# A three-layer interaction network: two chunks of a plain group in two rounded parts, and new orders at both ends

**Profile.** One profiled execution on the slowest core, in us unless ns is written; L12 is line 12 of the kernel. 1 busy time (PEld: TensorE's weight loads), 2 busy tenths in 40 slices (PEclk: granted clock), 3 DMA queues, 4 the chain that ended last, 5 costly groups with the idle time before them and its releaser, 6 DMA issues.

```text
span 1794.2 us, 18303 instructions
## 1 busy us (share of the span) xinstructions
PE 1763.8 (98%) x6532; PEld 1233.3 (69%) x6532; DVE 1675.3 (93%) x915; ACT 1216.6 (68%) x1090; POOL 1463.1 (82%) x322
## 2 busy tenths in 40 slices
PE   5999999999999999999999999999999999999998
PEld 3667767776776677677677767766776776777675
DVE  5999999999999999999999999999999999999995
ACT  3676776677667767767766776677677677667763
POOL 2788888888888888888888888888888888888885
PEclk8999999999999999999999999999999999999999
DMA  6333333323324323333333233243233332332310
GB/s 237 133 116 104 133 95 125 132 87 134 132 80 138 126 88 132 115 106 132 93 128 132 86 135 131 80 138 126 90 132 111 109 132 91 130 133 85 135 27 21
DMA packets 54171, 205.82 MB, mean 115 GB/s; under 512 B 10688, under 2 KB 11584, under 8 KB 45632
## 3 DMA queue, kind: packets, MB, share of 16 engines
q1 hardware_dynamic: 54080, 204.65, 34.3%
HBM read 153.75 MB, written 0.52 MB: 86 GB/s over the span
## 4 chain that ended last, share of the span: by engine, by line
PE 98%; DMA 1%; DVE 0%; ACT 0%; SPq 0%; issue 0%; ACTq 0%; DVEq 0%
PE ACC L483 25%; PE ACC L490 23%; PE ACC L492 23%; PE ACC L499 23%; PE ACC L505 3%; DMA X<-in_xrows 1%; DVE ZS L265 0%; ACT ZH L398 0%; DVE ZL L281 0%; ACT HP L382 0%; SPq L165 0%; ACT R L410 0%; ACT H L415 0%; DVE S L295 0%; ACT R L419 0%
## 5 line engine op out<-in xcount | busy, mean ns | idle before, releaser
L356 POOL TENSOR_TENSOR ZL<-ZS,ZH 128x2048 fp32r<-128x2048 f32 x318 | 1462.9, 4619 | 322.7 <-ACT ZH L398 320.6
L265 DVE TENSOR_TENSOR ZS<-HP,X 128x2048 f32<-128x2048 f32 x448 | 1011.5, 2281 | 93.2 <-PE ACC L483 76.7
L398 ACT ACTIVATE ZH<-ZS 128x2048 fp32r<-128x2048 f32 x318 | 606.0, 1906 | 21.7 <-DVE ZS L265 20.1
L490 PE MATMUL ACC<-ZH,WL 128*128 128x512 f32 x1536 | 474.6, 431 | 10.1 <-ACT ZH L398 10.1
L382 ACT ACTIVATE HP<-H 128x512 f32<-128x512 f32 x256 | 153.9, 601 | 475.1 <-DVE ZS L265 465.9
L483 PE MATMUL ACC<-ZS,WF 128*128 128x512 f32 x1024 | 460.2, 592 | 0.0
L499 PE MATMUL ACC<-ZL,WH 128*128 128x512 f32 x1536 | 421.2, 396 | 3.1 <-DVE ZL L281 3.1
L492 PE MATMUL ACC<-ZH,WH 128*128 128x512 f32 x1536 | 422.4, 397 | 0.0
L490 PEld LDWEIGHTS ACC<-ZH,WL 128*128 128x128 f32 x1536 | 290.3, 189 | 131.2 <-issue 71.5
L499 PEld LDWEIGHTS ACC<-ZL,WH 128*128 128x128 f32 x1536 | 288.4, 188 | 74.5 <-DVE ZL L281 4.0
L492 PEld LDWEIGHTS ACC<-ZH,WH 128*128 128x128 f32 x1536 | 289.7, 189 | 70.7
(11 more groups left out here) (31 smaller groups left out, 384.7 us busy)
## 6 DMA issues: line engine op xcount, KB each, us to landing
X<-in_xrows SPq DMA_DIRECT2D x62, 2048.0 KB, 7.6
H<-H SPq DMA_DIRECT2D x256, 128.0 KB, 2.3
XD<-in_xdup SPq DMA_DIRECT2D x64, 256.0 KB, 2.9
H<-H SPq DMA_DIRECT2D x256, 64.0 KB, 2.0
X<-in_xrows SPq DMA_DIRECT2D x4, 1024.0 KB, 8.2
X<-in_w SPq DMA_DIRECT2D x7, 256.0 KB, 10.0
WF<-in_w SPq DMA_DIRECT2D x2, 256.0 KB, 11.6
out<-X SPq DMA_DIRECT2D x3, 128.0 KB, 1.8
```

The source lines that it names most:

```text
L265: nc.vector.tensor_tensor(ZS[:, m % PSLOTS, :, :], h, x, ALU.mult).then_inc(done, 1)
L356: nc.gpsimd.tensor_tensor(ZL[:, n % LSLOTS, :, :], ZS[:, m % PSLOTS, :, :], ZH[:, n % HSLOTS, :, :], ALU.subtract).then_inc(low_by_pool, 1)
L398: nc.scalar.activation(ZH[:, n % HSLOTS, :, :], src, ACT.Copy).then_inc(high_ready, 1)
L490: nc.tensor.matmul(acc, wl[:, c, :], ZH[:, n % HSLOTS, c, :], start=(first and c == 0), stop=False)
```

**Starting point.**

| what | value |
|---|---|
| median of 3 runs | 1797.07 us (1795.3 to 1797.59) |
| profiled execution: own time, span | 1795.95 us, 1794.2 us |
| busy share of the span: TensorE, VectorE, ScalarE, GpSimd | 98%, 93%, 68%, 82% |
| 1000 to 1100 us, busy: TensorE, VectorE, ScalarE, GpSimd | 100.00, 94.94, 70.35, 83.91 us |
| 0 to 50 us, busy: TensorE, VectorE, ScalarE, GpSimd | 27.48, 29.17, 19.60, 9.31 us |
| 1740 to 1794.2 us, busy: TensorE, VectorE, ScalarE, GpSimd | 47.23, 34.45, 22.02, 30.35 us |
| granted TensorE clock: 0 to 50, 50 to 100, 1000 to 1100, 1740 to 1794.2 us | 0.89, 0.94, 1.00, 0.93 |

**Computes.**

```python
h = x0                                   # 512 x 32 x 64
for i in range(3):
    Wk = Ws[i].reshape(128, H, 32)       # H is 32, then 64, 64
    xk = relu(einsum('bhd,bmd,ohm->bod', h, x0, Wk) + bs[i])
    if i != 2:
        outs.append(xk[:, :64]); h = xk[:, 64:]
    else:
        outs.append(xk)
return concatenate([o.sum(axis=-1) for o in outs], axis=1)   # 512 x 256
```

**Patch.** In layer 2 (index 1) group 2 becomes "mixed": its first two chunks stay plain, the other two go through ScalarE, GpSimd and the three products of parts. Layer 3 keeps its plain group. The weights are put in a new order in memory, so that one slice of them is split and the rest is plain. At the start TensorE multiplies zeros (`R3`) four times ahead of the first tile and four times ahead of the first layer 2; the hidden half of tile 0 is spread from ScalarE's queue; in iteration 1 the subtraction of group 0 comes one product earlier. ScalarE's ReLU of layer 2 moves from the end of an iteration to the next one, behind its first rounding; in the last iteration the second copy and the first rounding of layer 3 come ahead of the ReLU of the tile before.

```diff
+PARTS = {1: 2, 2: 0}
+WARM = 4
-    return ("vector", "pool", "plain", "pool")[q]
+    return ("vector", "pool", "mixed" if PARTS[layer] else "plain", "pool")[q]
+def parts(i, layer, q):
+    k = kind(i, layer, q)
+    return slice(G, G) if k == "plain" else slice(G - PARTS[layer], G) if k == "mixed" else slice(0, G)
+def spread_by_act(t):
+    return t == 0
...
         @block.vector    # in the loop over i
                     product(i, 1, 1)
+                    if i == 1:
+                        low(i, 1, 0)
                     product(i, 1, 2)
                 if 0 <= i - 1 <= TILES:
                     sum12(i - 1)
                 if live(i - 1):
-                    low(i, 1, 0)
+                    if i > 1:
+                        low(i, 1, 0)
                     product(i, 1, 3)
...
         @block.gpsimd
+            nc.gpsimd.memset(R3[:, :], 0.0).then_inc(blank, 1)
             for g in POOL_NO:
...
-                nc.gpsimd.tensor_tensor(ZL[:, n % LSLOTS, :, :], ZS[:, m % PSLOTS, :, :], ZH[:, n % HSLOTS, :, :],
+                c = parts(*g)
+                nc.gpsimd.tensor_tensor(ZL[:, n % LSLOTS, c, :], ZS[:, m % PSLOTS, c, :], ZH[:, n % HSLOTS, c, :],
                                         ALU.subtract).then_inc(low_by_pool, 1)
...
         @block.scalar    # relu(t, layer) of layers 1 and 2, behind the ReLU of the hidden half
+                if spread_by_act(t):
+                    spread_hidden(act, t, layer)
...
         @block.scalar    # in the loop over i
                 if live(i):
                     high(i, 0, 0)
+                if live(i - 2):
+                    relu(i - 2, 1)
                 if live(i - 1):
                     high(i, 1, 0)
                 if live(i - 2):
                     copy_operand(i, 2, 0)
                 if live(i - 1):
                     high(i, 1, 1)
+                if i == TILES + 1:
+                    copy_operand(i, 2, 1)
+                    high(i, 2, 0)
                 if live(i - 3):
                     relu(i - 3, 2)
-                if live(i - 2):
+                if live(i - 1):
+                    high(i, 1, 2)
+                if live(i - 2) and i <= TILES:
                     copy_operand(i, 2, 1)
...
-                if live(i - 2):
+                if live(i - 2) and i <= TILES:
                     high(i, 2, 0)
...
                 if live(i - 2):
+                    high(i, 2, 2)
                     high(i, 2, 3)
-                if live(i - 1):
-                    relu(i - 1, 1)
...
         @block.tensor
+            def keep_warm(acc, count):
+                for _ in range(count):
+                    nc.tensor.matmul(acc, R3[:, 0:OUT], R3[:, :], start=True, stop=True)
+            pe.wait_ge(blank, 1)
+            keep_warm(ACC[0][:, :], WARM)
             for i in range(TILES + 2):
...
+                    acc = wait_bank(i, layer)
+                    if i == 1:
+                        keep_warm(acc, WARM)
                     if i == layer:
                         pe.wait_ge(wf_loaded[layer - 1], 16)
                         pe.wait_ge(w_low, layer)
-                    acc = wait_bank(i, layer)
...
-                if q == PLAIN:
-                    plain(g, acc, WF[:, layer - 1, :, :], False)
-                else:
-                    k = SPLIT.index(q)
-                    wh, wl = WH[:, layer - 1, k, :, :], WL[:, layer - 1, k, :, :]
+                if kind(*g) in ("plain", "mixed"):
+                    plain(g, acc, WF[layer], range(parts(*g).start), False)
+                if kind(*g) != "plain":
+                    k = ORDER[layer].index(G * q + parts(*g).start)
+                    wh, wl = WH[layer][:, k:k + G, :], WL[layer][:, k:k + G, :]
                     split_high(g, acc, wh, wl, q == 0)
                     split_low(g, acc, wh, q == Q - 1)
```

More of the change, by code:

```diff
@@ L17 @@
 Q = 4
-SPLIT = (0, 1, 3)
-NS = len(SPLIT)
-PLAIN = 2
+MIXED = 2
+PARTS = {1: 2, 2: 0}
 HEADS = 2
+WARM = 4
 XSLOTS, PSLOTS, HSLOTS, LSLOTS = 4, 4, 4, 3
@@ L46, in kind, with chunk_order @@
         return "plain" if i < HEADS else "pool"
-    return ("vector", "pool", "plain", "pool")[q]
+    return ("vector", "pool", "mixed" if PARTS[layer] else "plain", "pool")[q]
+def parts(i, layer, q):
+    k = kind(i, layer, q)
+    return slice(G, G) if k == "plain" else slice(G - PARTS[layer], G) if k == "mixed" else slice(0, G)
+def chunk_order(layer):
+    whole = [G * MIXED + c for c in range(G - PARTS[layer])]
+    return [c for c in range(G * Q) if c not in whole] + whole
+ORDER = {layer: chunk_order(layer) for layer in (1, 2)}
+NP = {layer: G * (Q - 1) + PARTS[layer] for layer in (1, 2)}
+def spread_by_act(t):
+    return t == 0
 GROUPS = [(i, layer, q) for i in range(TILES + 2) for layer in range(3) if live(i - layer)
@@ L56, in numbered @@
     return {g: n for n, g in enumerate(g for g in GROUPS if kind(*g) in kinds)}
-POOL_NO, VECTOR_NO, PLAIN_NO = numbered("pool"), numbered("vector"), numbered("plain")
-SPLIT_NO, SLOT_NO = numbered("pool", "vector"), numbered("pool", "plain")
+POOL_NO, VECTOR_NO, PLAIN_NO = numbered("pool", "mixed"), numbered("vector"), numbered("plain", "mixed")
+SPLIT_NO, SLOT_NO = numbered("pool", "vector", "mixed"), numbered("pool", "plain", "mixed")
 SPLITS, SLOTTED = list(SPLIT_NO), list(SLOT_NO)
@@ L85, in cin_kernel @@
         W1H, W1L = sb("W1H", [128, G, OUT], f32r), sb("W1L", [128, G, OUT], f32r)
-        WF = sb("WF", [128, 2, G, OUT])
-        WH = sb("WH", [128, 2, NS, G, OUT], f32r)
-        WL = sb("WL", [128, 2, NS, G, OUT], f32r)
+        WF = {n: sb(f"WF{n}", [128, G * Q - NP[n], OUT]) for n in (1, 2)}
+        WH = {n: sb(f"WH{n}", [128, NP[n], OUT], f32r) for n in (1, 2)}
+        WL = {n: sb(f"WL{n}", [128, NP[n], OUT], f32r) for n in (1, 2)}
         bias_sb = sb("bias_sb", [128, 3])
@@ L105, in cin_kernel @@
         W1T = X[:, 2, 1, :].rearrange("p (g o) -> p g o", g=G)
-        WS = X[:, 3, :, :].rearrange("p (w n) (g o) -> p w n g o", w=2, g=G)
+        staged = X[:, 3, :, :].rearrange("p j (g o) -> p (j g) o", g=G)
+        WS = {1: staged[:, 0:NP[1], :], 2: staged[:, NP[1]:NP[1] + NP[2], :]}
         OUTS = X[:, 0, 0:2, :].rearrange("p a (b c) -> p (a b) c", b=2)
@@ L119, in cin_kernel @@
         w_high, w_low = sem("w_high"), sem("w_low")
-        cleared = sem("cleared")
+        cleared, blank = sem("cleared"), sem("blank")
         x_head = [sem(f"x_head{n}") for n in range(HEADS)]
@@ L127, in cin_kernel @@
         narrow_ready, narrow_used = sem("narrow_ready"), sem("narrow_used")
-        plain_ready, plain_used = sem("plain_ready"), sem("plain_used")
-        pool_ready, vector_ready = sem("pool_ready"), sem("vector_ready")
+        product_ready, vector_ready = sem("product_ready"), sem("vector_ready")
+        plain_used = sem("plain_used")
         high_ready, high_used = sem("high_ready"), sem("high_used")
@@ L140, in wait_low, with spread_hidden @@
         def wait_low(engine, g):
-            if kind(*g) == "pool":
+            if kind(*g) == "vector":
+                engine.wait_ge(low_by_dve, VECTOR_NO[g] + 1)
+            else:
                 engine.wait_ge(low_by_pool, POOL_NO[g] + 1)
-            else:
-                engine.wait_ge(low_by_dve, VECTOR_NO[g] + 1)
         def wait_relu(engine, i, layer):
             engine.wait_ge(relu_done[layer], i - layer + 1)
+        def spread_hidden(engine, t, layer):
+            engine.wait_ge(hidden_done[layer], t + 1)
+            lay0, lay1 = H[layer][:, 0, :], H[layer][:, 1, :]
+            src = HID if layer == 0 else 0
+            rows = lay0[src:src + HID, :]
+            engine.dma_start(lay0[HID - src:2 * HID - src, :], rows).then_inc(lay0_loaded[layer], 16)
+            engine.dma_start(lay1[BLK:BLK + HID, :], rows).then_inc(lay1_loaded[layer], 16)
+            engine.dma_start(lay1[0:BLK, :], rows[BLK:HID, :]).then_inc(lay1_loaded[layer], 16)
+            engine.dma_start(lay1[128 - BLK:128, :], rows[0:BLK, :]).then_inc(lay1_loaded[layer], 16)
         @block.sync
@@ L167, in load_weights @@
             def load_weights(w, wd):
[L168 to L180, removed]
+                n = NP[w + 1]
+                sp.dma_start(WS[w + 1], wd[:, 0:n, :]).then_inc(ws_loaded[w], 16)
+                sp.dma_start(WF[w + 1][:, :, :], wd[:, n:G * Q, :]).then_inc(wf_loaded[w], 16)
             load_xd(0)
@@ L204, in _ @@
                     if t >= XSLOTS:
-                        sp.wait_ge(pool_ready, POOL_NO[t - XSLOTS + 2, 2, Q - 1] + 1)
+                        sp.wait_ge(product_ready, SLOT_NO[t - XSLOTS + 2, 2, Q - 1] + 1)
                     load_x(t)
-                if live(i):
-                    spread_hidden(i, 0)
-                if live(i - 1):
-                    spread_hidden(i - 1, 1)
+                if live(i) and not spread_by_act(i):
+                    spread_hidden(sp, i, 0)
+                if live(i - 1) and not spread_by_act(i - 1):
+                    spread_hidden(sp, i - 1, 1)
```

(62 more changed lines are left out.)

**Effect.** Change in run time: -1.3%.

The changed kernel took 1773.56 us (median of 4 runs, 1773.11 to 1774.01) against 1797.33 us before: a ratio of 0.9868, 95% interval 0.9854 to 0.9882, or 23.8 us less. That lies inside the predicted range, but 6.6 us above the predicted 1767 us.

What follows compares the result with a forecast made beforehand. The prediction took TensorE, busy 100 of 100 us in the steady stretch, as the bound. Savings of 19 + 8 + 3.5, about 30 us, off 1797.33 us led to 1767 us, range 1757 to 1782 us.

Steps and rivals of the forecast that it cites:

- the start: First tiles: zeros, the shorter wait for ScalarE, the earlier subtraction and the second queue together save 8 us.
- the middle: Steady stretch: two chunks of layer 2 changed over save 0.32 us a tile; 19 us taken in the sum.
- the end: Last tiles: the wait of 3.15 us goes, but the subtractions behind it then hold; 3.5 us taken.
- The price of a chunk: TensorE in layer 2's group: 0.86 us for a plain chunk against 0.70 us for a split one.
- The other engines kept up: Steady stretch: GpSimd, at 25.4 us of about 26.8 us a tile (95%), has room, so TensorE stays without waits.
- the strongest way to the other side: Every tile: GpSimd falls behind, stalls TensorE about 0.7 us, gains are lost: about 1805 us; chance of slower 0.05.
- warm clock: First eight matmuls, 6.74 us against 3.43 us later: zeros multiplied ahead raise TensorE's clock and save about 3 us.
- a shorter wait: At 50.94 us: TensorE's wait of 4.13 us for ScalarE goes, as layer 2's ReLU moves behind the rounding.
- the second queue: At the start: counted as help within the 8 us, with no size of its own.
- The rival: Start, posed in the follow-up on the ends alone: GpSimd's added subtractions eat the lead of some 5 us; no chance given.
- the wait of 3.15 us for the rounding: At the end: this wait goes, but the subtractions behind it then hold; part of the 3.5 us.

**Why the prediction was right in the whole and wrong in the start.**

**The main cause.** The change made the kernel 23.8 us faster because two chunks of layer 2 in every tile went from float32 matmuls to three products of rounded parts, on an engine that is busy without a break. TensorE's group of four chunks fell from 3.43 to 3.11 us, the period of a tile from 27.313 to 26.993 us, and 60 periods of 0.320 us are 19.2 of the 22.3 us between the two spans. With the mixed group alone and both ends as before, the kernel took 1775.88 us against 1797.51 us, with the same period of 26.993 us.

The prediction added up 19 us for the middle, 8 us for the start and 3.5 us for the end. Between the spans the middle gave 19.2 us, the start 0.2 us and the end 2.9 us. The total lies in the stated range because the range was wide enough for a start that gave nothing, not because the start was foreseen.

**The price of a chunk was right.** The prediction took 0.86 us for a plain chunk (3.43 us by 4) and 0.70 us for a split one (2.80 us by 4), 0.32 us for two. The trace has 0.320 us a tile.

**The other engines kept up, as forecast.** The prediction put GpSimd at 95% of a tile. After the change five whole subtractions of 4631 ns and a half one of 2434 ns are 25.6 us of 26.99 us, 95%; from 1000 to 1100 us the trace has it busy for 93.55 us. Its idle time for ScalarE between 100 and 1700 us fell from 253.4 to 96.8 us: the new work went into waits. In that stretch TensorE waited for nobody. The half cost 2434 ns, not 2310 ns.

As the strongest way to the other side the prediction had GpSimd fall behind and stall TensorE by 0.7 us a tile, about 1805 us. That figure doesn't follow from its term: 64 stalls of 0.7 us are 45 us, and on top of the predicted 1767 us they make about 1812 us.

More work on GpSimd didn't slow VectorE: its products took 2281 ns before, with GpSimd busy 82% of the span, and 2282 ns after, with 91%. The Trainium skill (SBUF — State Buffer, "Who interferes with whom") says that a VectorE instruction with at most one SBUF input, outside its two-port modes, does not contend with GpSimd. The trace agrees, with these numbers: of the two inputs of a product, the copied hidden half lies in PSUM and only the other in SBUF.

**The step that failed: 8 us at the start, as the sum of warm clock, a shorter wait and the second queue.** It was worth 0.2 us at tile 3, counted at the start of the narrow matmul that marks each tile. The second queue had been counted as help. It let SyncE run ahead, so that the input load of tile 3 (2048 KB) was issued at 44.66 us, ahead of the spread of layer 2's hidden half of tile 0 at 45.77 us. The spread landed 7.1 us after its issue, where others of its size took 2.3 us; ScalarE also lost 2.58 us to issuing it. TensorE then waited 2.60 us for GpSimd, whose work had come late, and four plain matmuls soon after took 3.26 us instead of 1.88 us, with a granted clock of 0.83 from 60 to 70 us: part of that stretch ran at 1.2 GHz instead of 2.4 GHz. The lead of 5.6 us at tile 2 was gone.

The runs showed that this was the cause of most of it. With only that spread put back on SyncE's queue, the kernel took 1769.02 us, 4.5 us less, the clock from 60 to 70 us was 1.00, and tile 3 came 4.3 us ahead of the kernel before. With the spread left on ScalarE's queue and the load held back until it had landed, the spread took 2.3 us and the kernel 1770.87 us. So the collision of the spread with the load was the larger part (2.7 of 4.5 us, and 2.6 of 4.1 us at tile 3). The rival, that GpSimd's added work ate the lead, is not the cause of these 4.5 us, for they came back with that work in place. With the new ends and no mixed group the one profiled execution lost the lead between tiles 2 and 3 all the same (4.1 us ahead, then 3.2 us behind); it was the slowest of ten, and by the median that kernel gained 4.2 us.

With the spread back on SyncE's queue the start was still worth only 4.3 us at tile 3, not 8. The prediction let the wait of 4.13 us for ScalarE ahead of tile 2's matmuls go; 1.53 us of it were left there, and TensorE then waited 1.67 us for GpSimd and 1.09 us for VectorE. VectorE was busy 39.73 of the 40 us from 40 to 80 us, and the chain of waits ran through its work from 44.71 to 56.39 us, so VectorE set the pace of that stretch. Of the 4.3 us the zeros are 2.5 us (80.92 to 78.47 us), and the new orders together with layer 1's second queue 1.8 us (82.72 to 80.92 us, between the kernels without zeros); no run takes these apart.

The second queue shows no gain in layer 1 either. Without zeros the copy of tile 0's hidden half started at 24.22 us with the spread on ScalarE's queue, and at 23.67 us with it on SyncE's and both ends as before, where the ReLU started at 17.05 and 17.03 us. No run changed that queue alone.

The Trainium skill (DMA: Bandwidth & Descriptors, "Issuing engines are not separate DMA queues") says that transfers from the scalar and the sync engine run on the same 16 DMA engines and interleave, and that issuing from several engines saves only the time that it takes to start them. The trace agrees on the sharing: the spread took 7.1 us beside the load and 2.3 us without it.

**The zeros were worth less than said.** The prediction gave them 3 us. They cut the first eight matmuls from 6.74 to 3.70 us, but the transfer behind them took part of it back: without them the kernel with the spread on SyncE's queue took 1.9 us more (1769.02 to 1770.94 us).

**The end gave less than said.** The prediction took 3.5 us. From tile 63 to the end the time fell from 72.64 to 69.76 us, 2.9 us, of which two mixed groups are 0.6 us, so the new orders gave 2.2 us (3.4 us in the profiled execution without the mixed group). As forecast, the wait of 3.15 us for the rounding went, and VectorE's subtraction then held TensorE, for 2.31 us until 1754.96 us.

**What stays open.** The two halves of the change measured alone gave 21.6 and 4.2 us, 25.8 us together, and the whole 23.8 us. The ends alone scattered over 4.8 us in ten runs, so whether those 2 us are more than scatter was not settled. Part of that scatter goes with TensorE's clock: the five executions with a mean granted clock of 0.995 or 0.996 took 1793.97 to 1795.83 us, the five with 0.997 to 0.999 took 1791.06 to 1792.63 us.

What sets the clock behind a wait is open too. Of the 2.6 us of the collision at tile 3 some 1.7 us are slow matmuls: from the end of TensorE's wait for GpSimd to the end of the mixed group took 5.81 us with the collision and 4.14 us with the load held back. But ahead of tile 2 TensorE waited 1.52 us in the whole change and 1.53 us with the spread back on SyncE's queue, and the four matmuls behind took 2.04 and 1.17 us. So that the longer wait lowered the clock is not shown.

**What to carry to other kernels.**

Where one engine is busy without a break, price a change by that engine's time per unit and then ask whether the engines that take the work over have waits to put it in; here 2.4 us of new work per tile fitted into GpSimd's idle time. A second queue for small urgent transfers is no gain by itself: look at what the first queue will issue earlier once it is free, and at what the issuing engine would have done in that time. A lead at the start counts only at the point where the steady pace begins, so follow a marker of each tile until its distance stays the same.

**What the runs showed of the hardware.**

- Four small transfers issued from ScalarE held it for 2.53 to 2.60 us, 0.51 to 0.70 us each, though they were only issued there.
- Two transfers of 128 KB that were issued 1.1 us and more behind a load of 2048 KB, from another queue, landed after 7.1 us, about when the load did (8.1 us after 44.66 us); with the load held back they took 2.3 us.
- Four matmuls of a plain half group took 3.26 us soon after a wait of 2.60 us, and 1.88 us where there was no wait or one of 0.97 us. After equal waits of 1.52 and 1.53 us in two kernels, four matmuls took 2.04 us in one and 1.17 us in the other.
